# A causal mask added by TensorE: two bf16 matmuls with halves of an identity, or one sum of 64 products of powers of two

### What does this kernel compute?

```python
q, k = rope(q), rope(k)                                   # per head: 512 tokens x 8 channels
scores = einsum('bhqd,bhkd->bhqk', q, k) / sqrt(8)
scores = where(tril(ones((T, T))), scores, -inf)
o = einsum('bhqk,bhkd->bhqd', softmax(scores), v)
x = layernorm(x + o @ W_out.T)
r = sigmoid(mix(x, mu_r) @ W_r.T);  k2 = square(relu(mix(x, mu_k) @ W_k.T))
out = layernorm(x + r * (k2 @ W_v.T))
```

### Which lines change?

The operands `halves` (an identity cut in two) and `future` (0 or -1e30, for 64 queries at a time) go, and with them the loop over the two halves of the queries. In their place stand `of_query` and `of_key`, both 64 x 128 for each half of the rows. Row c of `of_query` is -2^88 for queries below 2c, -2^12 for query 2c, and 0 above; row c of `of_key` is 2^-38 at key 2c, 2^38 at key 2c+1, and 0 elsewhere. Their product over the 64 rows has one term for each pair of query and key: -2^126 or -2^50 where the key lies in the future, -2^-26 for an even query at its own key, and 0 elsewhere. Each part therefore gets one matmul of the mask for each half of the rows. GpSimd builds the new operands with eight selections of 64 x 128, where it had four of 64 x 256.

```diff
@@ -78,8 +77,10 @@
             return ctx.enter_context(nc.semaphore(name))
         ident = sb("ident", [128, 128])
-        halves = sb("halves", [128, 2, 128], bf16)
-        future = sb("future", [128, 2, 128], bf16)
+        of_query = sb("of_query", [128, 128], bf16)
+        of_key = sb("of_key", [128, 128], bf16)
         cos = sb("cos", [128, T])
         sin = sb("sin", [128, T])
         w_in = sb("w_in", [128, 2, 2, 128])
@@ -309,7 +310,7 @@
             for m in mul_of:
                 pe.wait_ge(m, B)
             pe.wait_ge(S["v_ready"], B)
-            pe.wait_ge(S["masks"], 2)
+            pe.wait_ge(S["masks"], 8)
             pe.wait_ge(S["consts_in"], 16)
             def take(*use):
@@ -324,15 +325,13 @@
                         pe.wait_ge(S[name], n + 1)
                 return single[i % 3]
-            def causal(bank, a, to):
+            def causal(a, to):
                 rows = slice(64 * a, 64 * a + 64)
-                for k in range(2):
-                    mask = future[rows, k, :]
-                    if len(to.shape) == 3:
-                        mask = mask.unsqueeze(1).to_broadcast((64, 2, 128))
-                    mm = pe.matmul(to, halves[rows, k, :], mask, start=False, stop=(k == 1), skip_group_check=True)
-                return mm
+                keys = of_key[rows, :]
+                if len(to.shape) == 3:
+                    keys = keys.unsqueeze(1).to_broadcast((64, 2, 128))
+                return pe.matmul(to, of_query[rows, :], keys, start=False, stop=True, skip_group_check=True)
...
                     for a in range(2):
                         tile(a, int(use[1]), 3, 0, True)
                     for a in range(2):
-                        mm = causal(banks, a, banks[:, 512 * a + 384:512 * a + 512])
+                        mm = causal(a, banks[:, 512 * a + 384:512 * a + 512])
                 elif use[0] == "B":
                     for a in range(2):
                         tile(a, int(use[1]), 2, 128, True)
                     for a in range(2):
                         tile(a, int(use[1]), 0, 0, False)
                     for a in range(2):
-                        mm = causal(banks, a, banks[:, 512 * a:512 * a + 512].rearrange(
+                        mm = causal(a, banks[:, 512 * a:512 * a + 512].rearrange(
                             "p (k q) -> p k q", q=128)[:, 0:4:3])
                 else:
                     for b in range(2):
                         for a in range(2):
                             tile(a, b, 1, 256 * b, b == 0)
                     for a in range(2):
-                        mm = causal(banks, a, banks[:, 512 * a:512 * a + 512].rearrange(
+                        mm = causal(a, banks[:, 512 * a:512 * a + 512].rearrange(
                             "p (b k q) -> p b k q", b=2, k=2)[:, :, 1])
                 mm.then_inc(S["pair_full"], 1)
@@ -840,17 +839,21 @@
             pool.memset(ka[:, :, :].bitcast(f32), 1.0).then_inc(S["rows_set"], 1)
             pool.memset(qa[:, :, :].bitcast(f32), 0.0).then_inc(S["rows_set"], 1)
-            pool.memset(halves[:, :, :], 0.0).then_inc(S["fills"], 1)
-            pool.memset(future[:, :, :], 0.0).then_inc(S["fills"], 1)
+            pool.memset(of_query[:, :], -2.0 ** 88).then_inc(S["fills"], 1)
+            pool.memset(of_key[:, :], 0.0).then_inc(S["fills"], 1)
             pool.wait_ge(S["fills"], 7)
-            for a in range(2):
-                rows = slice(64 * a, 64 * a + 64)
-                for tile, op, fill in ((halves, ALU.not_equal, 1.0), (future, ALU.is_ge, NEG)):
-                    last = pool.affine_select(out=tile[rows], in_=tile[rows], compare_op=op, fill=fill, base=0,
-                                              pattern=[[64, 2], [-1, 128]], channel_multiplier=1)
-                last.then_inc(S["masks"], 1)
-                pool.wait_ge(S["masks"], a + 1)
+            for k in range(2):
+                for a in range(2):
+                    rows = slice(64 * a, 64 * a + 64)
+                    after(pool, S["masks"], 4 * k + 2 * a)
+                    pool.affine_select(out=of_query[rows], in_=of_query[rows], compare_op=ALU.is_ge,
+                                       fill=(-2.0 ** 12, 0.0)[k], base=k - 1, pattern=[[-1, 128]],
+                                       channel_multiplier=2).then_inc(S["masks"], 1)
+                    pool.affine_select(out=of_key[rows], in_=of_key[rows], compare_op=ALU.not_equal,
+                                       fill=(2.0 ** -38, 2.0 ** 38)[k], base=k, pattern=[[-1, 128]],
+                                       channel_multiplier=2).then_inc(S["masks"], 1)
+            pool.wait_ge(S["masks"], 8)
```

More of the change, by code:

```diff
@@ L16 @@
 EPS = 1e-5
-NEG = -1.0e30
 SCALE = float(HD) ** -0.5
```

### What did one profiled run look like?

The page is one execution under the profiler, slowest core; times in us unless marked ns, Lnnn a source line. Parts: engine busy times, 40 slices in busy tenths (PEclk is TensorE's granted clock), DMA queues, the critical chain, the costliest instruction groups (busy, mean ns, idle before and its releaser), DMA issues.

```text
span 391.4 us, 8969 instructions
## 1 busy us (share of the span) xinstructions
PE 339.7 (87%) x3184; PEld 196.0 (50%) x3184; DVE 309.1 (79%) x486; ACT 235.5 (60%) x432; POOL 164.9 (42%) x284
## 2 busy tenths in 40 slices
PE   5977969999999999999999999999999884977710
PEld 2533535555556555555556555655555433644600
DVE  2886898688888988888989888898888325499974
ACT  2332313476767777677777676777767763655533
POOL 8554621334433443343433443334333330466633
PEclk9998985699999999999999999999999996599975
DMA  4599990223433232322432333233240100000007
GB/s 147 180 277 334 322 313 26 60 61 89 107 76 84 62 83 70 94 63 64 103 83 60 85 91 77 58 86 78 69 103 5 31 0 2 1 0 0 3 0 215
DMA packets 25850, 35.83 MB, mean 92 GB/s; under 512 B 5328, under 2 KB 15312, under 8 KB 25808
## 3 DMA queue, kind: packets, MB, share of 16 engines
q1 hardware_dynamic: 25808, 35.28, 31.9%
HBM read 22.15 MB, written 12.58 MB: 89 GB/s over the span
## 4 chain that ended last, share of the span: by engine, by line
PE 68%; DVE 11%; issue 6%; SPq 4%; DMA 3%; ACT 3%; POOL 2%; DVEq 1%; POOLq 0%; ACTq 0%
PE ps_av L425 20%; PE single L387 16%; PE pair L348 12%; PE pair L334 7%; PE single L451 2%; DVE nmax L652 2%; PE single L434 2%; PE pair L298 2%; PE single L376 2%; DMA sin<-in_rope_sin 2%; PE single L441 1%; DMA xt<-in_x_t 1%; PE single L496 1%; DVE x L737 1%; DVE rot_b L648 1%
## 5 line engine op out<-in xcount | busy, mean ns | idle before, releaser
L553 ACT ACTIVATE probs<-single 128x512 f32<-128x512 f32 x320 | 173.5, 597 | 76.6 <-PE single L387 74.9
L652 DVE TENSOR_REDUCE nmax<-pair 128x8 f32<-128x1024 f32 (+2 forms) x160 | 190.5, 1221 | 30.3 <-PE pair L334 29.9
L892 POOL TENSOR_SCALAR_AFFINE_SELECT probs<-probs 128x512 f32<-128x512 f32 x128 | 80.0, 637 | 151.3 <-ACT probs L553 151.2
L387 PE MATMUL single<-qa,ka 64*128 64x384 f32 (+3 forms) x512 | 87.7, 374 | 2.2 <-ACT probs L553 1.4
L425 PE MATMUL ps_av<-probs,vs 128*32 128x512 f32 (+3 forms) x1024 | 89.5, 445 | 0.1
L387 PEld LDWEIGHTS single<-qa,ka 64*128 64x128 f32 x512 | 48.4, 190 | 64.3 <-ACT probs L553 55.6
L348 PE MATMUL pair<-ka,qa 62*128 62x512 f32 (+3 forms) x512 | 74.5, 356 | 5.0 <-DVE nmax L652 2.6
L334 PE MATMUL pair<-future,halves 64*128 64x256 bf16 (+1 forms) x640 | 59.9, 263 | 0.0
L348 PEld LDWEIGHTS pair<-ka,qa 62*128 62x128 f32 x512 | 46.4, 195 | 15.1 <-issue 6.0
L298 PE MATMUL pair<-xt,wqk_t 128*128 128x512 f32 x64 | 32.5, 655 | 9.9 <-DMA xt<-in_x_t 9.9
L425 PEld LDWEIGHTS ps_av<-probs,vs 128*32 128x32 f32 x1024 | 22.3, 108 | 20.3 <-issue 15.2
(11 more groups left out here) (73 smaller groups left out, 309.4 us busy)
## 6 DMA issues: line engine op xcount, KB each, us to landing
ka<-k_rows SPq DMA_DIRECT2D x128, 64.0 KB, 2.6
qa<-q_rows SPq DMA_DIRECT2D x128, 64.0 KB, 2.7
q_rows<-split SPq DMA_DIRECT2D x8, 512.0 KB, 4.1
k_rows<-split SPq DMA_DIRECT2D x8, 512.0 KB, 4.2
xt<-in_x_t SPq DMA_DIRECT2D x8, 256.0 KB, 4.9
k_rows<-split SPq DMA_DIRECT2D x8, 256.0 KB, 4.7
z_all<-in_x SPq DMA_DIRECT2D x8, 256.0 KB, 3.0
out<-z_all SPq DMA_DIRECT2D x4, 512.0 KB, 4.3
```

What stands on the lines that cost most here:

```text
L387: return pe.matmul(bank_of("p2", n, t)[:, at:at + T - 128 * j], ka[rows, cc, tok + 128 * j:tok + 128 * j + 128], qa[rows, cc, tok + 128 * ...
L553: act.activation(probs[:, n % 2, t, :], bank_of("p2", n, t)[:, :], ACT.Exp, scale=SCALE).then_inc(S["exp_done"], 1)
L652: return dve.tensor_reduce(dst, src, AX.X, ALU.max, negate=True)
L892: pool.affine_select(out=view, in_=view, compare_op=ALU.is_ge, fill=0.0, base=0, pattern=[[0, view.shape[1]], [1, 128]], channel_multiplie ...
```

### How fast was the old version?

| | before |
|---|---|
| time, median of 3 runs | 391.69 us (389.93 to 396.19) |
| profiled execution: its own time | 393.15 us |
| its span | 391.4 us |
| TensorE matmul busy | 339.7 us (87%) |
| VectorE busy | 309.1 us (79%) |
| ScalarE busy | 235.5 us (60%) |
| GpSimd busy | 164.9 us (42%) |
| matmuls of the mask | 640, with 59.9 us busy, 263 ns each |

### Did it help?

The edit saved 1.1% of the run time.

| | before | after |
|---|---|---|
| time, median of 20 runs each | 391.49 us | 386.98 us |
| ratio, 95% interval | | 0.9893 (0.9868 to 0.9917) |
| span of the profiled execution | 391.4 us | 384.0 us |
| matmuls of the mask | 640 | 320 |

The kernel is about 4.5 us faster, or 1.1%: a third of the matmul streams that were taken out, which are an estimated 13.6 us (0.42 us in each of 32 steps).

The account below looks back on a forecast made before the run. The prediction took TensorE as the bound in the 32 attention steps: 0.42 us saved a step gives 13.6 us, less about 1.5 us for VectorE and GpSimd, about 12 us in sum; hence 379.5 us, range 375 to 385 us.

Parts of the forecast that it names:

- TensorE is the bound: In the 32 attention steps, TensorE's matmuls are busy for 49.91 of 50 us, with the mask's matmuls in that full queue.
- The size of the removed streams: In the masked parts, 128 columns cost about 53 ns of streaming; one stream per half remains, saving 0.42 us a step.
- What was taken off: About 1.5 us off the 13.6 us gain, for VectorE sometimes holding the banks and GpSimd delaying the first rotation.
- GpSimd's building of the operands: Before the first rotation, longer building of the operands may delay it by up to a microsecond.
- The way to a slower kernel: In the steps, TensorE with gaps falls to a 0.70 clock, costing 21 us, about 399 us; slower by over 2%: 0.03.

### Why was the prediction wrong?

The prediction was 379.5 us, in a range of 375 to 385 us; 386.98 us were measured. The direction was right, the gain was 4.5 us, not 12; a change within 2%, as the ratio of 0.9893 is, had been given a chance of 0.21.

**Main cause.** Half of the mask's streams went, 0.42 us a step (one group of four heads), but most of that time became waiting for banks of PSUM. In the settled steps (12 to 27) 0.175 us of it arrived. A step has five masked parts of the first pass, B1, B0, A1, C and A0, and between them five pairs of score tiles of the second pass, whose three banks ScalarE frees with its exponents. The part between two pairs that do not wait (B0) paid in full, 0.111 us for one stream of 256 columns. The parts A1 and C paid 0.026 of 0.16 us on average, because the fourth pair of score tiles behind them reuses a bank whose exponent on ScalarE ends 1.62 us after the third pair began, in both kernels; only in each fourth step, where a transposition of outputs lies between, is TensorE later than that. A0 and B1 paid 0.037 of 0.16 us, because the first pair behind them waits for an exponent too, and in every second step for VectorE's read of the outputs. With the single mask in B0 alone the kernel took 388.95 us, and with it everywhere but in B0 390.55 us, beside 391.57 us of the kernel before: three quarters of the removed columns were worth about 1 us, which is not clear of noise. With exponents over half the columns, in the kernel before and in the changed one, A1 and C paid 0.141 us. For A0 and B1 the cause is shown in part: with exponents and reductions both over half, they paid 0.046 us on average, the full 0.16 us in two of four kinds of step.

**The step that failed: "TensorE is the bound".** It was read from matmuls that were busy for 49.91 of 50 us. After the change they are busy for 49.83 of 50 us, with about 0.245 us more of waits in a step (0.42 us removed, 0.175 us arrived). The record of a matmul lasts beyond the start of the next one (after the change, the stretched row of the fourth pair of score tiles ends at 264.57 + 0.78 = 265.35 us, and the next matmul starts at 265.28 us), and the first of two score tiles streams while the second waits for its bank, so short waits leave no gap in the row. The Trainium skill, "Perfetto Trace Analysis", Identifying the Most-Contended Engine, says that the busy share of matmuls is no good measure of how close TensorE is to its peak, and points to the share of weight loads. On the first the trace agrees, as the 49.91 and 49.83 us show; the weight loads, with 28.81 of these 50 us before and 28.25 after, do not show the waits either. The starts of the records do: in steps without that transposition the fourth pair's second tile starts 1.67 us after the third pair in both kernels, 0.05 us after the exponent that frees its bank.

**The size of the removed streams** was right: 53 ns for 128 columns and one stream per half of the rows, with the halves side by side. B0's stretch shrank by 0.106 to 0.111 us in four pairs of kernels (the change itself, B0 alone, and both pairs with short exponents), and in two of four kinds of step the whole 0.42 us arrived once exponents and reductions were short. The Trainium skill, "TensorE: Matmul & The Clock Gate", Back-to-back issue gap, gives an isolated gap of N/2.4 + 2.5 ns for N columns at the full clock; for 256 columns that is an estimate of 109 ns, and the trace agrees.

**What was taken off**, about 1.5 us for VectorE and GpSimd, was the mis-sized term. About 0.245 us a step did not arrive, 7.6 us in 31 steps (0.42 less 0.175, times 31). VectorE was named, ScalarE, with 36.22 of 50 us busy, was not; yet the chain of a pair of tiles, their two exponents and the next tile on the bank held TensorE at that share: 0.53 us to the first exponent, 1.09 us for the two and 0.05 us to the tile. When the exponents were shortened, VectorE did take over: the changed kernel then took 382.09 us, 4.9 us below the kernel before with the same exponents. With reductions shortened too, it was 373.73 us against 382.18 us, 8.5 us apart.

**GpSimd's building of the operands**, feared to delay the first rotation by up to a microsecond, was no term: that rotation began at 10.82 us after the change and at 10.71 us before. **The way to a slower kernel**, a lower clock in the steps, did not come: the granted clock was 1.00 between 180 and 230 us.

### What carries over to other kernels?

Before pricing work taken from an engine that looks full, find in its order the points at which it takes a buffer back from another engine, and measure the time from the producer's tile to the reuse: work between the two costs nothing as long as it is shorter than that chain. Work saved pays only in stretches where the next such point is not yet waiting, so take it from there, or shorten the chain first. Starts of successive instructions, stretch by stretch in both traces, show this where busy shares do not.

### What did the runs show of the hardware?

- A bank handed back by ScalarE was taken by the next matmul 0.05 us after the end of the exponent's record, in step after step; behind VectorE's `o_tok` it was 0.15 us.
- Two exponents of 128 x 512 in a row took 1.09 us, two of 128 x 256 took 0.66 us: half the columns saved 0.43 us of each pair, not half of its time.
